# Attention mixing factors: one compact load a block, spread on ScalarE, in place of sixteen loads

**Profiler page.** The page is one execution under the profiler, slowest core; times in us unless marked ns, Lnnn a source line. Parts: engine busy times, 40 slices in busy tenths (PEclk is TensorE's granted clock), DMA queues, the critical chain, the costliest instruction groups (busy, mean ns, idle before and its releaser), DMA issues.

```text
span 2124.5 us, 31099 instructions
## 1 busy us (share of the span) xinstructions
PE 1875.1 (88%) x10776; PEld 1512.1 (71%) x10776; DVE 1222.8 (58%) x3872; ACT 560.4 (26%) x1314; POOL 1325.7 (62%) x850
## 2 busy tenths in 40 slices
PE   2799999999999999788776978888767999998798
PEld 1688888888888888544435767777655888887686
DVE  3643454443443432377855656465648888885575
ACT  1422333223332223111131121212123333333210
POOL 4888888888888888688888787777885000000100
PEclk9999999999999999866586998889887999999899
DMA  9977887777787777799799999999969666653884
GB/s 291 226 158 149 145 157 148 159 148 146 151 158 152 137 133 137 202 233 207 143 307 188 209 195 207 183 210 185 204 133 249 216 212 209 215 180 117 305 292 151
DMA packets 502384, 400.77 MB, mean 189 GB/s; under 512 B 356932, under 2 KB 369476, under 8 KB 502228
## 3 DMA queue, kind: packets, MB, share of 16 engines
q1 hardware_dynamic: 380164, 369.74, 60.5%
q0 software_dynamic: 119952, 28.99, 22.0%
q10 hardware_dynamic: 2112, 0.07, 0.1%
HBM read 244.05 MB, written 154.62 MB: 188 GB/s over the span
## 4 chain that ended last, share of the span: by engine, by line
PE 67%; SPq 17%; DMA 6%; DVE 6%; issue 2%; ACT 1%; POOL 0%; DVEq 0%; POOLq 0%; ACTq 0%
PE pr_out_bank L365 26%; PE gn_acc L365 12%; SPq L1373 9%; PE pr_v_bank L365 7%; PE edge_sum L249 6%; PE ex_y_bank L365 6%; SPq L1390 2%; PE at_acc L365 2%; PE nm_io_bank L872 2%; DMA done<-qk_halves 2%; SPq L196 1%; DVE nm_wide L1093 1%; DMA at_k<-qk_halves 1%; DVE edge_sel L237 1%; PE gn_h L1951 1%
## 5 line engine op out<-in xcount | busy, mean ns | idle before, releaser
L297 POOL DMA_INDIRECT table<-edge_ring,edge_row x831 | 1314.7, 1582 | 309.9 <-issue 226.3
L237 DVE SCALAR_TENSOR_TENSOR edge_sel<-edge_dst_all,edge_dst_f,upper 128x128 f32<-128x128 int16 x831 | 317.3, 438 | 92.3 <-PE edge_sum L249 61.2
L365 PE MATMUL pr_out_bank<-pr_norm_xT_hi,pr_w_hi 128*128 128x512 f32 (+1 forms) x832 | 327.8, 394 | 0.0
L365 PE MATMUL pr_out_bank<-pr_norm_xT_lo,pr_w_hi 128*128 128x512 f32 (+1 forms) x832 | 319.5, 384 | 0.0
L365 PE MATMUL pr_out_bank<-pr_norm_xT_hi,pr_w_lo 128*128 128x512 f32 (+1 forms) x832 | 318.7, 383 | 0.0
L249 PEld LDWEIGHTS edge_sum<-edge_attr,edge_sel 128*128 128x128 f32 x1662 | 236.9, 213 | 110.7 <-DVE edge_sel L237 80.3
L249 PE MATMUL edge_sum<-edge_attr,edge_sel 128*128 128x65 f32 x1662 | 244.3, 297 | 73.4 <-DVE edge_sel L237 71.7
L2292 POOL DMA_INDIRECT ex_w_raw<-in_w_exp,ex_row x4 | 5.2, 1295 | 337.0 <-issue 337.0
L262 ACT ACTIVATE edge_ring<-edge_sum 128x260 f32<-128x260 f32 (+1 forms) x209 | 80.3, 385 | 399.0 <-PE edge_sum L249 311.3
L365 PEld LDWEIGHTS pr_out_bank<-pr_norm_xT_lo,pr_w_hi 128*128 128x128 f32 x832 | 156.7, 188 | 32.1
L365 PEld LDWEIGHTS pr_out_bank<-pr_norm_xT_hi,pr_w_lo 128*128 128x128 f32 x832 | 157.1, 189 | 28.3
(11 more groups left out here) (206 smaller groups left out, 3216.2 us busy)
## 6 DMA issues: line engine op xcount, KB each, us to landing
edge_dst_all<-dst SPq DMA_DIRECT2D x103, 256.0 KB
edge_attr<-in_edge_attr SPq DMA_DIRECT2D x103, 256.0 KB
qk_halves<-pr_stage SPq DMA_DIRECT2D x48, 512.0 KB
h_pre_T<-pr_stage SPq DMA_DIRECT2D x48, 512.0 KB
gn_pre<-h_pre_T SPq DMA_DIRECT2D x48, 512.0 KB, 6.7
done<-qk_halves SPq DMA_DIRECT2D x16, 1024.0 KB
table<-edge_ring,edge_row POOLq DMA_INDIRECT x831
pr_norm_x<-in_x SPq DMA_DIRECT2D x12, 1024.0 KB
```

What stands on the lines that cost most here:

```text
L237: op = dve.scalar_tensor_tensor(out=self.sel[q][0:rows, j, 0:rows], in0=self.dst_all[k][0:rows, t:t + m * (rows - 1) + 1:m], scalar=self.d ...
L297: pool.indirect_dma_start(self.c.table[t], bass.IndirectOffsetOnAxis(ap=self.row[k][0:rows, j:j + 1], axis=0), self.sums[k][0:rows, j, :], ...
L365: mm = pe.matmul(out, a, c, start=first and i == 0, stop=last and i == n - 1)
```

**Old kernel.**

| what | value |
|---|---|
| time, median of three runs | 2129.61 us (2125.56 to 2130.16) |
| profiled execution | 2126.26 us, span 2124.5 us |
| busy share: PE, PEld, DVE, ACT, POOL | 88%, 71%, 58%, 26%, 62% |
| chain that ended last, by engine | PE 67%, SPq 17%, DMA 6%, DVE 6% |
| of it SPq L1373 (the factor loads), SPq L1390 (q, k) | 9%, 2% |
| 1240 to 1280 us: PE, DVE, ACT, POOL busy | 33.67, 27.30, 8.31, 32.05 us of 40; PE clock 0.91 |
| copy by ScalarE, 128x260 f32 (L262) | 385 ns |
| scatter by GpSimd (L297) | 831, mean 1582 ns, the last at 1629.1 us |

**Reference program.**

```python
vw = v * jax.nn.softmax(o_hat, axis=1)
kv = jnp.einsum('bshd,bshe->bsde', k, vw)
r = jnp.einsum('bshd,bsde->bshe', q / i, kv) * jax.nn.sigmoid(i_hat)
values = r.reshape(B, S, E)
return values @ W_out.T + b_out
```

**Change tried.** The sixteen loads of each block but the first become one load (two in the last block) into a compact `factors` tile, 128x32x8, issued for block b+2 while block b runs. ScalarE then spreads it: sixteen copies, each with a scale by partition (`own`) that is 1 in the eight partitions of its token place and 0 elsewhere, fill all of `mix[b % 2]`, zeros too, so `mix[1]` is no longer zeroed. The copies stand in four quarters between ScalarE's other work. VectorE waits for the last quarter in place of the loads.

```diff
+        factors = [sb(f"factors{k}", [P, GROUPS, HEADS]) for k in range(2)]
+        own = sb("own", [P, GT])
...
-    def mix_loads(n):
-
-        return [(t, len(range(t, n, GT))) for t in range(GT)]
-
-    def load_mix(b, eng, first, step=2):
-        part = [i for i, (g0, g1) in enumerate(MIX_PARTS) if g0 <= b * CH < g1][0]
-        eng.wait_ge(mix_stored[part], 16)
-        rows = c.mix[b * BT:b * BT + sizes[b], :]
-        for t, g in mix_loads(sizes[b])[first::step]:
-            src = rows[t:t + (g - 1) * GT + 1:GT, :].rearrange("g (a h) -> a g h", a=HEADS)
-            eng.dma_start(mix[b % 2][t * HEADS:(t + 1) * HEADS, 0:g, t * HEADS:(t + 1) * HEADS], src
-                          ).then_inc(mix_in[b % 2], 16)
...
+    def load_factors(sp, b):
+
+        sp.wait_ge(mix_stored[mix_part(b)], 16)
+        if b >= 3:
+            sp.wait_ge(hi_or_mix, spread_at(b - 2))
+        rows = c.mix.rearrange("t (a h) -> (t a) h", a=HEADS)
+        for m, g0, g1 in mix_parts_of(b):
+            at = (b * GROUPS + g0) * P
+            sp.dma_start(factors[b % 2][0:m, g0:g1, :],
+                         rows[at:at + (g1 - g0 - 1) * P + m, :].rearrange("(g p) h -> p g h", p=m)
+                         ).then_inc(mix_in[b % 2], 16)
...
-                else:
-                    sp.wait_ge(prepared, 1)
                 load_v(b + 1)
-                load_mix(b + 1, sp, 0, 1)
+                for ahead in [1, 2] if b == 0 else [b + 2]:
+                    if ahead < NB:
+                        load_factors(sp, ahead)
...
+        def spread_mix(b, quarter):
+
+            if quarter == 0:
+                act.wait_ge(mix_in[b % 2], factors_landed(b))
+                act.wait_ge(near_ready, (b - 1) * STEPS)
+            if b == 1 and quarter == 0:
+                act.wait_ge(prepared, 1)
+            for m, g0, g1 in mix_parts_of(b):
+                for t in range(quarter * 4, quarter * 4 + 4):
+                    op = act.activation(mix[b % 2][0:m, g0:g1, t * HEADS:(t + 1) * HEADS],
+                                        factors[b % 2][0:m, g0:g1, :], ACT.Copy, scale=own[0:m, t:t + 1])
+            if quarter == 3:
+                op.then_inc(hi_or_mix, 1)
...
                 split_r(b, 0)
                 split_r(b, 1)
+                spread_mix(b + 1, 0)
                 keep(quads, 1)
+                spread_mix(b + 1, 1)
                 keep(quads, 2)
+                spread_mix(b + 1, 2)
                 by_token(b + 1, 0)
+                spread_mix(b + 1, 3)
                 keep(quads, 3)
...
-            if step == 0:
-                dve.wait_ge(mix_in[b % 2], landings(b, GT))
+            if step == 0 and b == 0:
+                dve.wait_ge(mix_in[0], 16 * GT)
+            elif step == 0:
+                dve.wait_ge(hi_or_mix, spread_at(b))
...
-        dve.memset(mix[1][:, :, :], 0.0).then_inc(prepared, 1)
+        dve.tensor_reduce(own[:, :], c.ident[:, :].rearrange("p (t h) -> p t h", h=HEADS), AX.X, ALU.add
+                          ).then_inc(prepared, 1)
```

More of the change, by code:

```diff
@@ L1340, in attend_stage @@
         kt_ready, scored, near_ready, mixed = sem("kt_ready"), sem("scored"), sem("near_ready"), sem("mixed")
-        r_hi_ready, r_ready = sem("r_hi_ready"), sem("r_ready")
+        hi_or_mix, r_ready = sem("hi_or_mix"), sem("r_ready")
         acc_mm, acc_free, rest_ready = sem("acc_mm"), sem("acc_free"), sem("rest_ready")
@@ L1361, in landings, with mix_part, load_first_mix, mix_parts_of @@
         return (b // 2 + 1) * 16 * dmas
-    def mix_loads(n):
-        return [(t, len(range(t, n, GT))) for t in range(GT)]
-    def load_mix(b, eng, first, step=2):
-        part = [i for i, (g0, g1) in enumerate(MIX_PARTS) if g0 <= b * CH < g1][0]
-        eng.wait_ge(mix_stored[part], 16)
-        rows = c.mix[b * BT:b * BT + sizes[b], :]
-        for t, g in mix_loads(sizes[b])[first::step]:
-            src = rows[t:t + (g - 1) * GT + 1:GT, :].rearrange("g (a h) -> a g h", a=HEADS)
-            eng.dma_start(mix[b % 2][t * HEADS:(t + 1) * HEADS, 0:g, t * HEADS:(t + 1) * HEADS], src
-                          ).then_inc(mix_in[b % 2], 16)
+    def mix_part(b):
+        return [i for i, (g0, g1) in enumerate(MIX_PARTS) if g0 <= b * CH < g1][0]
+    def load_first_mix(eng, first):
+        eng.wait_ge(mix_stored[mix_part(0)], 16)
+        for t in range(first, GT, 2):
+            eng.dma_start(mix[0][t * HEADS:(t + 1) * HEADS, :, t * HEADS:(t + 1) * HEADS],
+                          c.mix[t:t + (GROUPS - 1) * GT + 1:GT, :].rearrange("g (a h) -> a g h", a=HEADS)
+                          ).then_inc(mix_in[0], 16)
+    def mix_parts_of(b):
+        full, left = sizes[b] // GT, sizes[b] % GT * HEADS
+        return [(P, 0, full)] + ([(left, full, full + 1)] if left else [])
+    def load_factors(sp, b):
[8 more added lines that the diff above has]
+                         ).then_inc(mix_in[b % 2], 16)
+    def factors_landed(b):
+        return 16 * GT * (b % 2 == 0) + 16 * ((b + 1) // 2 + len(mix_parts_of(b)) - 1)
+    def high_at(b, i):
+        return b * (CH + 1) + i + 1 + (1 if i >= 2 else 0)
+    def spread_at(b):
+        return (b - 1) * (CH + 1) + 3
     EARLY_FREE = 11
@@ L1429, in sp_program @@
             if i == 0:
-                load_mix(0, sp, 0)
+                load_first_mix(sp, 0)
         before.over(sp)
@@ L1575, in split_r @@
             bank = r_bank[i % 2][:, :].rearrange("p (c t) -> p c t", c=CH)[:, :, 0:r]
-            act.activation(r_hi[i % 2][:, :, 0:r], bank, ACT.Copy).then_inc(r_hi_ready, 1)
+            act.activation(r_hi[i % 2][:, :, 0:r], bank, ACT.Copy).then_inc(hi_or_mix, 1)
         def keep(quads, at):
@@ L1586, in act_program @@
             edges.keep(act, *quad)
-        load_mix(0, act, 1)
+        load_first_mix(act, 1)
         for quad in share.quads(0)[2:FIRST]:
@@ L1636, in split_r @@
             r = subtiles(sizes[b])[order(sizes[b])[i]]
-            dve.wait_ge(r_hi_ready, b * CH + (i + 1))
+            dve.wait_ge(hi_or_mix, high_at(b, i))
             bank = r_bank[i % 2][:, :].rearrange("p (c t) -> p c t", c=CH)[:, :, 0:r]
```

**Forecast.** The prediction took SyncE's queue of loads to bound the attention stage: 36 us gained over twelve blocks, plus the first block's 7 us of issue, less some ScalarE delay, gave 2095 us, range 2062 to 2130.

**Outcome.** Run time went down by 1.6%.

| | before | after |
|---|---|---|
| time, median (range), four runs each, side by side | 2127.59 us (2124.92 to 2130.16) | 2093.31 us (2091.15 to 2096.69) |
| ratio | | 0.984, 95% interval 0.982 to 0.9861 |
| span of the profiled execution, mean granted clock | 2124.5 us, 0.922 | 2092.2 us, 0.932 |
| GpSimd's last scatter starts | 1629.1 us | 1628.1 us |

What follows compares the result with a forecast made beforehand.

Steps and rivals of the forecast that it cites:

- the hold of about 13 us behind q, k and v stays: SyncE's queue, each block: the one load stands behind v as before, so its hold of about 13 us stays.
- the fifteen issues, 7 us, become a wait of 3 to 4 us until 4096 packets are taken in: SyncE's queue, each block: 6.94 us of issues go; the store waits 2.6 us instead, with losses 3 to 4.
- while the sixteen go out, the DMA engines are far from full, at 33.2%: DMA engines during the mixing loads: 3151 packets in 6 us took 33.2% of sixteen engines, about 10 ns each.
- VectorE's wait of some 10 us a block for factors is no gain in itself and becomes another wait: VectorE, attention stage: 105.6 us of factor waits in 11 blocks go, but mostly become waits for q, k and v.
- ScalarE's copies cost 6 us a block, all but about 1 us hidden: ScalarE, each block: sixteen added copies take about 6 us; most hides, perhaps 1 us does not.
- 7 us more from the first block's sixteen loads: First block of the attention stage: its 7 us of issue go too, added to the gain.
- the twelve times 3 us: SyncE's queue over twelve blocks: about 3 us gained in each, 36 us in all.
- TensorE leaves room, and the scatters don't take the gain back: TensorE, busy 34 of 40 us, allows about twice the gain; GpSimd's scatters end 50 us later, so it reaches the end.
- The way to slower: SyncE's queue: the one load holds it about 13 us, not 7, giving 2202 us; chance of slower 0.17.

**Why the prediction was right, and where a term of it missed.**

**The main cause.** The attention stage was paced by SyncE's queue, which issued or was held for all but 1.4 of a block's 37.2 us, and the change cut what sixteen small loads a block cost it. With one load, the time for factors and the store behind them fell from 21.6 to 18.1 us a block, and a block from 37.2 to 33.9 us. With the one load cut into sixteen again, and all else of the change kept, the kernel took 2125.66 us, against 2124.75 us for the kernel before beside it; the uncut one took 2093.31 us. Sixteen loads of 128 partitions each gave nothing either (2144.95 us), and one load without look-ahead and copies gave all of the gain (2083.48 us).

**Forecast: the hold of about 13 us behind q, k and v stays.** Right. The one load was held 14.8 us, the mean of nine blocks, by the same data; the first of the sixteen had been held 13.9 us.

**Forecast: the fifteen issues, 7 us, become a wait of 3 to 4 us until 4096 packets are taken in.** Right. The store waited 3.37 us on average. The price came from the trace of before: about 10 ns of one engine a packet. After the change it was 10.2 ns in one block, and 11.5 and 14.0 ns in two others that moved more bytes; in the first of these the share that SyncE's packets took of the engines was 70.0%, twice the 35.5% of before. The 32-byte pieces stayed: the whole program moved 502,384 packets before and 501,056 after. The Trainium skill, page "DMA: Bandwidth & Descriptors", section "Why a DMA increments its semaphore by 16 and not by 1", says that one descriptor moves one contiguous run of the last dimension. The trace agrees: joining sixteen loads into one took only 0.3% off the count of packets.

**Forecast: while the sixteen go out, the DMA engines are far from full, at 33.2%.** Misread in part. That was the share of SyncE's queue alone. In the same 6 us GpSimd's scatters took another 40.1%:

```profile
q0 software_dynamic: 554, 0.13, 40.1%
q1 hardware_dynamic: 3151, 0.18, 33.2%
```

The wait worked out from it held all the same, since after the change SyncE's packets went through at twice the pace beside scatters that took 38.8%.

**Forecast: VectorE's wait of some 10 us a block for factors is no gain in itself and becomes another wait.** The first half is right, and shown: with one load that wasn't ahead, and no copies, VectorE still waited 54.3 us for factors and the kernel took 2083.48 us; with the load a block ahead it took 2084.77 us. The second half said that the wait mostly becomes one for q, k and v. That came true in part only. Of 105.6 us, 38.3 us came back as waits for scores and some 10 us as waits for ScalarE's copies, and ScalarE's own wait for k's data fell from 50.3 to 25.5 us.

**Forecast: ScalarE's copies cost 6 us a block, all but about 1 us hidden.** The effect was right as far as it could be measured. Four copies take 1.69 us on end, sixteen 6.8 us. Without them the kernel was some 6 to 9 us faster over twelve blocks, 0.5 to 0.7 us a block, a difference not clear of noise; a block of the profile was 1.1 us shorter.

**Forecast: 7 us more from the first block's sixteen loads.** Wrong. From the first score to the next block's q load passed 55.6 us before (1110.5 to 1166.11) and 55.9 us after (1113.0 to 1168.92). Two loads are issued there now; they took 10.35 us and held the edge load behind them 3.24 us, and ScalarE waited 17.2 us for the first. The blocks behind it gave what the twelve times 3 us had put on them: nine blocks 3.26 us each, and from the last block's turn to the end of the stage passed 76.3 us before (1500.89 to 1577.2) and 70.1 us after (1474.33 to 1544.4), 6.2 us less. So the stage's 35.3 us are 29.4 and 6.2 us, less 0.3 us at the start.

That the total came within 2 us is luck in part. The sum was 36 us, plus 7 us for the first block, less a delay by ScalarE of perhaps 1 us a block; a gain of 34.6 us, as forecast, makes that delay 8.4 us in all. The 3 us a block were too few, since without the copies a block was 4.4 us shorter than before (32.8 us against 37.2); the 7 us never came. The two misses offset each other.

**Forecast: TensorE leaves room, and the scatters don't take the gain back.** Right. TensorE was busy 320.19 of the 360 us from 1160 to 1520 us, in place of 305.92 us. The last scatter starts where it did, at 1628 us, but the GNN stage doesn't wait for it to begin: its first matmul starts at 1567.2 us in place of 1600.9 us, and its last such matmul at 1876.8 us in place of 1910.6 us, so it keeps the lead. The room for about twice the gain, which the forecast saw, looks too large: with the factor loads of blocks 3 to 12 left out altogether the kernel took 2073.11 us, 20 us less, and TensorE was then busy 93% of the time from 1160 to 1500 us.

**The way to slower** was a store held as long behind the factors as the factors behind v, 13 us in place of 7. It was held 3.37 us. How long a transfer is held went with what stood ahead of it: with the later factor loads left out, the same store stood right behind v, whose load carries eight times the bytes of the factors and comes behind q and k, and was held 10.61 us in one block, 10.0 us on average.

What stays open: TensorE's matmuls were busy 1857.4 us after the change, 17.7 us less, for the same 10776 of them. In the stage alone TensorE was busy 18.0 us less (387.2 before, 369.3 after, for the same 3428 matmuls) and idle 17.3 us less, at a mean granted clock of 0.86 and 0.90. The shorter busy time by itself doesn't bring the gain: with the load cut into sixteen it was 373.0 us, and the kernel took as long as before. How much of the gain goes through it here isn't shown.

**What to carry to other kernels.**

When the chain that ends last runs through the queue that issues transfers, count issues before bytes: behind the hold by earlier data, 4096 packets of 32 bytes took that queue 6.94 us in sixteen issues and 3.36 us in one. The Trainium skill, page "DMA: Bandwidth & Descriptors", section "Rules for kernel authors", advises to join many small transfers into one large one and says that under 64 KB one pays mostly overhead. The runs agree with the joining: here sixteen loads of 8 KB made one of 128 KB, and the kernel took 2093.31 us with the one and 2125.66 us with the sixteen. A long wait of a compute engine for the last of such loads is often only where the queue's pace shows: to load a block ahead without shortening the queue gave nothing here (2125.66 us).

**What the runs showed of the hardware that was not expected.**

An issue isn't one price: with 256 packets in each, a load of 128 partitions by two pieces took SyncE a median of 0.469 us and one of eight partitions by 32 pieces 0.366 us, and the kernel with the former ended 0.6% above the one before the change.

A load also leaves packets beyond its data, and their number goes with its shape: the counts of the whole program fit eight for a load of eight partitions and sixteen for a larger one. Before, 192 such loads of eight partitions, after, 13 larger ones: 192 x 8 - 13 x 16 = 1328, just the difference of 502,384 and 501,056. The two kernels with the load cut again, 202 loads of eight partitions and 180 larger ones, should then move 502,464 and 503,728 packets; they moved 502,465 and 503,729.

The granted clock of TensorE was higher after the change. From 1160 to 1520 us (busy us of PE, PEld, DVE, ACT and POOL, PE clock, DMA share, GB/s), before and then after:

```profile
1160.00:1520.00 360.00, 305.92 (x2768) 258.17 (x2766) 225.01 (x748) 76.03 (x107) 286.91 (x182) 0.88 1.05 202
```

```profile
1160.00:1520.00 360.00, 320.19 (x3014) 270.61 (x3010) 245.43 (x806) 158.78 (x313) 286.38 (x182) 0.93 1.09 215
```

The mean is a mix of the levels 1.2 and 2.4 GHz. TensorE was busy 85% of the window at 0.88 before and 89% at 0.93 after, and did 3014 matmuls in place of 2768.
